# Graph attention, layer norm and five gated steps on a 1024-node graph: the prologue's tile loop, first layer norm and adjacency rounding rebuilt

**Profile.** The page is one execution under the profiler, slowest core; times in us unless marked ns, Lnnn a source line. Parts: engine busy times, 40 slices in busy tenths (PEclk is TensorE's granted clock), DMA queues, the critical chain, the costliest instruction groups (busy, mean ns, idle before and its releaser), DMA issues.

```text
span 122.7 us, 1769 instructions; the slowest of 8 cores (121.1 to 122.7 us)
## 1 busy us (share of the span) xinstructions
PE 110.8 (90%) x556; PEld 86.9 (71%) x556; DVE 76.9 (63%) x243; ACT 68.3 (56%) x148; POOL 55.8 (45%) x81
## 2 busy tenths in 40 slices
PE   6979698989895999999999999999999999999820
PEld 6958387877675677778777787778777787887610
DVE  0207899997886258862488624895238962379980
ACT  4016799969906366821578314783237742464680
POOL 3014435663968913492043930419504099645500
PEclk9999999999999999999999999999999999999995
DMA  3699998000000000000000000000000000000005
GB/s 34 178 292 267 326 347 312 27 0 0 3 0 3 5 0 0 0 3 0 0 0 0 5 0 0 0 0 0 0 0 0 5 0 0 0 0 0 0 0 171
DMA packets 2456, 6.07 MB, mean 49 GB/s; under 512 B 400, under 2 KB 1040, under 8 KB 2448
## 3 DMA queue, kind: packets, MB, share of 16 engines
q1 hardware_dynamic: 2304, 5.90, 15.9%
q10 hardware_dynamic: 144, 0.07, 0.2%
HBM read 5.44 MB, written 0.52 MB: 49 GB/s over the span
## 4 chain that ended last, share of the span: by engine, by line
PE 60%; ACT 14%; DMA 9%; DVE 8%; POOL 2%; issue 2%; SPq 2%; DVEq 0%; POOLq 0%
PE bank L982 27%; DMA adj_in<-adj_turned 9%; PE bank L991 8%; PE bank L995 7%; PE bank L992 7%; PE bank L1040 3%; PE bank L1032 2%; DVE nlogit L623 2%; ACT adjT L438 2%; PE bank L1028 2%; PE bank L1027 2%; ACT adjT L424 2%; ACT adj_in L557 1%; DVE g_lo L662 1%; ACT prob L434 1%
## 5 line engine op out<-in xcount | busy, mean ns | idle before, releaser
L982 PE MATMUL bank<-adjT,hN_hi 128*128 128x512 f32 x80 | 23.5, 403 | 1.7 <-ACT hN_hi L480 1.7
L982 PE MATMUL bank<-adjT,hN_lo 128*128 128x512 f32 x80 | 22.9, 402 | 0.0
L381 POOL TENSOR_TENSOR adj_in<-adj_in,hT 128x512 f32<-128x512 f32 x6 | 7.8, 1298 | 27.8 <-ACT adj_in L514 27.8
L982 PEld LDWEIGHTS bank<-adjT,hN_hi 128*128 128x128 f32 x80 | 14.5, 188 | 6.3 <-issue 2.5
L982 PEld LDWEIGHTS bank<-adjT,hN_lo 128*128 128x128 f32 x80 | 14.6, 188 | 3.1
L758 DVE TENSOR_TENSOR m_lo<-bank,m_hi 128x512 fp32r<-128x512 f32 x10 | 6.9, 688 | 11.5 <-ACT m_hi L501 11.5
L505 ACT ACTIVATE adj_in<-bank,bias 128x512 f32<-128x512 f32 x10 | 6.9, 689 | 11.7 <-PE bank L995 10.3
L991 PE MATMUL bank<-m_hi,gate_hi 128*128 128x512 f32 x29 | 12.3, 425 | 0.1
L501 ACT ACTIVATE m_hi<-bank 128x512 fp32r<-128x512 f32 x10 | 6.0, 599 | 10.7 <-PE bank L982 10.7
L932 PE MATMUL bank<-hs,prob 128*128 128x128 f32 x64 | 9.3, 288 | 2.4 <-POOL hs L341 2.0
L995 PE MATMUL bank<-m_lo,gate_hi 128*128 128x512 f32 x29 | 11.4, 395 | 0.0
(11 more groups left out here) (142 smaller groups left out, 243.1 us busy)
## 6 DMA issues: line engine op xcount, KB each, us to landing
adj_in<-adj_turned SPq DMA_DIRECT2D x8, 512.0 KB, 11.4
xT<-x_turned SPq DMA_DIRECT2D x1, 512.0 KB, 5.9
gate_in<-gate_w SPq DMA_DIRECT2D x1, 512.0 KB, 14.0
out<-adj_in SPq DMA_DIRECT2D x1, 256.0 KB, 2.3
head_in<-head SPq DMA_DIRECT2D x1, 128.0 KB, 5.8
out<-adj_in SPq DMA_DIRECT2D x1, 128.0 KB, 2.3
head_in<-head SPq DMA_DIRECT2D x1, 65.0 KB, 2.6
out<-adj_in ACTq DMA_DIRECT2D x1, 64.0 KB, 2.4
```

What stands on the lines that cost most here:

```text
L381: pool.tensor_tensor(rest[u], rest[u], before(n)[u][:], ALU.mult).then_inc(rest_ready[u], 1)
L982: i = pe.matmul(bM[o][:], part[k][:, q, :], adjT[:, k * HT + q, cols(o)], start=(first and part is parts[0] and q == 0), stop=(last and pa ...
```

**Old kernel.**

| | before |
|---|---|
| median of 3 runs | 124.41 us (124.38 to 124.59) |
| profiled execution, its own time | 124.61 us |
| its span on the slowest core | 122.7 us |
| TensorE busy | 110.8 us (90%) |
| VectorE busy | 76.9 us (63%) |
| ScalarE busy | 68.3 us (56%) |
| GpSimd busy | 55.8 us (45%) |

**Task.**

```python
# x: (8, 1024, 128), adj: (1024, 1024) of 0/1, symmetric
h  = x @ others_weight
u1, u2 = h @ a1, h @ a2
e  = u1[:, idx1] + u2[:, idx2]      # index pairs of the 1024 x 1024 grid
e  = where(e >= 0, e, 0.1 * e)
att = where(adj > 0, e, -9e15)
att = softmax(att, axis=1)
x  = layernorm(x + einsum('bik,bkl->bil', att, h) + x @ self_weight)
h  = x
for _ in range(5):                  # gated graph steps
    m  = adj @ h                    # m_in and m_out are the same here
    av = concatenate([m, m])
    u3 = h @ u3_w.T + u3_b
    z  = sigmoid(av @ w3_w.T + w3_b + u3)
    r  = sigmoid(av @ w4_w.T + w4_b + u3)
    hv = tanh(av @ w5_w.T + w5_b + (r * h) @ u5_w.T + u5_b)
    h  = (1 - z) * h + z * hv
return layernorm(x + h)
```

**Change tried.**

- The leaky step of the logits becomes one ScalarE Prelu each, from PSUM, in place of copies and VectorE instructions.
- The high part of the weighted h (g_hi) moves from ScalarE to GpSimd, and is computed from hs and prob.
- `deg` sums 513 elements, one of them -1, so that `extra` no longer needs `empty`; `empty` is found for two tiles at a time. The order of VectorE's small operations in the tile loop changes.
- The lower half of the adjacency is copied to its TensorE tensor by eight SBUF to SBUF DMAs in place of eight engine instructions. Two rows of 1024 are now 1040 elements apart.
- The deviation is a ScalarE Sqrt and a VectorE reciprocal in place of GpSimd's power; the Sigmoid table is loaded in step 0. The gate preparation on GpSimd comes in one piece.
- On TensorE, the order of the last products of the tile loop changes, and the first pass over the second half starts tile by tile.

```diff
     for t in range(NT):
-        sp.dma_start(adj_in[:, t, :], adj_turned[t * P:(t + 1) * P, :]).then_inc(adj_loaded[t], 16)
+        sp.dma_start(adj_in[:, t, 0:N], adj_turned[t * P:(t + 1) * P, :]).then_inc(adj_loaded[t], 16)
+    def turn_low(t):
+        sp.wait_ge(adj_loaded[t], 16)
+        sp.dma_start(adjT[:, t, 0:H].bitcast(F32), adj_in[:, t, 0:H]).then_inc(low_copied[t // HT], 16)
+    for t in range(HT):
+        turn_low(t)
     sp.dma_start(gate_in[:], gate_w).then_inc(gates_loaded, 16)
     sp.dma_start(bias_in[:], gate_b).then_inc(gates_loaded, 16)
+    for t in range(HT, NT):
+        turn_low(t)
...
+    pool.memset(adj_in[:, :, N:N + 1], -1.0).then_inc(const_ready, 1)
...
+    def weigh_high(t):
+        pool.wait_ge(hs_ready, t + 1)
+        pool.wait_ge(prob_ready, t + 1)
+        pool.tensor_scalar(g_hi[:, t, :], hs[:, t, :], prob[:, t, H:H + 1], 1.0, ALU.mult, ALU.mult)\
+            .then_inc(g_hi_ready, 1)
     for t in range(AHEAD):
         mark_absent(t)
     for t in range(NT):
-        if t == NT - 1:
-            add_gates()
-        elif t + AHEAD >= NT:
-            round_low(t + AHEAD - NT)
         scale_h(t)
+        weigh_high(t)
         if t + AHEAD < NT:
             mark_absent(t + AHEAD)
-    def first_deviation(u):
-        for p in range(2):
-            t = slice(u * HT + p * QT, u * HT + p * QT + QT)
-            pool.wait_ge(yve_ready[u], p + 1)
-            pool.tensor_tensor(yrs[:, t], yve[:, t], minus_half[:, t], ALU.pow).then_inc(yrs_ready[u], 1)
-        pool.wait_ge(minus_mean_ready[u], 1)
-        pool.wait_ge(yrs_ready[u], 2)
-        pool.tensor_tensor(nmr[:, t], minus_mean[:, t], yrs[:, t], ALU.mult).then_inc(nmr_ready[u], 1)
-    first_deviation(0)
+    add_gates()
     subtract_gates()
     round_gates()
-    first_deviation(1)
     split_gates()
...
-    def copy_row(t):
+    def row_logits(t):
         act.wait_ge(s_in_psum, t + 1)
-        act.activation(s_row[:, t, :], bV[t][:], ACT.Identity).then_inc(s_copied, 1)
+        act.activation(bV[t][:], bV[t][:], ACT.Prelu, scale=ALPHA, alpha=1.0 / ALPHA)\
+           .then_inc(row_logit_ready, 1)
+    def own_logits(k):
+        c = slice(2 * k, 2 * k + 2)
+        act.wait_ge(c_in_psum, k + 1)
+        act.activation(own_logit[:, c], bTiny[k][:, 0:2], ACT.Prelu, scale=ALPHA, alpha=1.0 / ALPHA)\
+           .then_inc(own_logit_ready, 1)
     def round_high(t):
         act.wait_ge(adj_loaded[t], 16)
-        act.activation(adjT[:, t, H:N], adj_in[:, t, H:N], ACT.Identity, accum_out=deg[:, t:t + 1])\
+        act.activation(adjT[:, t, H:N + 1], adj_in[:, t, H:N + 1], ACT.Identity, accum_out=deg[:, t:t + 1])\
            .then_inc(deg_ready, 1)
     def copy_h(half):
...
         act.activation(prob[:, t, :], nlogit[:, t, :], ACT.Exp, bias=nmax[:, t:t + 1], scale=-1.0,
                        accum_out=psum_[:, t:t + 1]).then_inc(prob_ready, 1)
-    def round_low(t):
-        act.activation(adjT[:, t, 0:H], adj_in[:, t, 0:H], ACT.Identity).then_inc(scalar_low_ready, 1)
-    def weigh_high(t):
-        act.wait_ge(weight_ready, t + 1)
-        act.activation(g_hi[:, t, :], h[:, t, :], ACT.Identity, scale=weight[:, t:t + 1])\
-           .then_inc(g_hi_ready, 1)
-    copy_row(0)
+    row_logits(0)
+    own_logits(0)
+    act.wait_ge(const_ready, 6)
     round_high(0)
     copy_h(0)
     round_high(1)
     exponentials(0)
+    own_logits(1)
     round_high(2)
-    copy_row(1)
     exponentials(1)
-    weigh_high(0)
+    row_logits(1)
     round_high(3)
     exponentials(2)
-    weigh_high(1)
     copy_h(1)
-    round_high(4)
-    exponentials(3)
-    weigh_high(2)
-    for t in range(4, NT):
+    for t in range(HT - 1, NT):
         if t + 1 < NT:
             round_high(t + 1)
         exponentials(t)
-        weigh_high(t - 1)
-    weigh_high(NT - 1)
-    for t in FIRST_SCALAR_ROUNDS:
-        round_low(t)
-    act.wait_ge(const_ready, 6)
-    act.activation(table_in[:, 1:2], minus_half[:, 0:1], ACT.Sigmoid)
-    for t in SCALAR_ROUNDS:
-        round_low(t)
+    act.activation(table_in[:, 0:1], eps[:], ACT.Sqrt)
+    def deviation(u, p):
+        t = slice(u * HT + p * QT, u * HT + p * QT + QT)
+        act.wait_ge(ymv_ready[u], p + 1)
+        act.activation(yve[:, t], ymv[:, t, 1], ACT.Sqrt, bias=eps[:]).then_inc(yve_ready[u], 1)
     def norm(u, dst, done):
         for q in range(QT, HT):
             t = u * HT + q
-            i = act.activation(dst(u, q), y0(t), ACT.Identity, bias=nmr[:, t:t + 1], scale=yrs[:, t:t + 1])
-        i.then_inc(done[u], 1)
+            act.activation(dst(u, q), y0(t), ACT.Identity, bias=nmr[:, t:t + 1], scale=yrs[:, t:t + 1])\
+               .then_inc(done[u], 1)
     def norm_second(u):
-        act.wait_ge(nmr_ready[u], 1)
+        act.wait_ge(nmr_ready[u], QT)
         norm(u, lambda u, q: hN_hi[u][:, q, :], first_hN_hi_ready)
         norm(u, lambda u, q: x1[:, u * HT + q, :], x1_ready)
-    norm_second(0)
+    def copy_input(u):
+        act.wait_ge(x1T_in_psum[u], 1)
+        act.activation(x1T[u][:], bC[u][:], ACT.Identity).then_inc(h_ready[u], 2)
+    deviation(0, 0)
+    deviation(0, 1)
     act.wait_ge(yT_in_psum, 1)
     act.wait_ge(all_empty_ready, 1)
     for p in range(2):
         act.activation(yT[:, part(p)], yT_psum[:, part(p)], ACT.Identity, bias=all_empty[:])\
            .then_inc(yT_ready, 1)
+    norm_second(0)
+    copy_input(0)
+    deviation(1, 0)
+    deviation(1, 1)
     norm_second(1)
-    for u in range(2):
-        act.wait_ge(x1T_in_psum[u], 1)
-        act.activation(x1T[u][:], bC[u][:], ACT.Identity).then_inc(h_ready[u], 2)
+    copy_input(1)
...
     for n in range(STEPS - 1):
         round_m(0, n)
+        if n == 0:
+            act.activation(table_in[:, 1:2], eps[:], ACT.Sigmoid)
...
-    def leaky_row(t):
-        dve.wait_ge(s_copied, t + 1)
-        dve.scalar_tensor_tensor(out=bV[t][:], in0=s_row[:, t, :], scalar=ALPHA, in1=bV[t][:],
-                                 op0=ALU.mult, op1=ALU.min).then_inc(row_logit_ready, 1)
-    def leaky_own(k):
-        c = slice(2 * k, 2 * k + 2)
-        dve.wait_ge(c_in_psum, k + 1)
-        dve.tensor_copy(c_raw[:, c], bTiny[k][:, 0:2]).then_inc(c_copied, 1)
-        dve.wait_ge(c_copied, k + 1)
-        dve.scalar_tensor_tensor(out=own_logit[:, c], in0=c_raw[:, c], scalar=ALPHA, in1=c_raw[:, c],
-                                 op0=ALU.mult, op1=ALU.min).then_inc(own_logit_ready, 1)
     def own_absent(t):
         c = slice(t, t + 1)
         dve.wait_ge(deg_ready, t + 1)
-        dve.tensor_scalar(c_absent[:, c], deg[:, c], 0.0, ABSENT, ALU.is_le, ALU.mult)\
+        dve.tensor_scalar(c_absent[:, c], deg[:, c], 0.0, ABSENT, ALU.is_lt, ALU.mult)\
            .then_inc(c_absent_ready, 1)
-    def own_logits(t):
+    def own_column(t):
         dve.wait_ge(c_absent_ready, t + 1)
         dve.wait_ge(own_logit_ready, t % HT // 2 + 1)
...
     def logits(t):
+        dve.wait_ge(absent_ready, t + 1)
         dve.wait_ge(c_col_ready, t + 1)
         dve.wait_ge(row_logit_ready, t // HT + 1)
-        dve.wait_ge(absent_ready, t + 1)
         dve.tensor_tensor_reduce(nlogit[:, t, 0:H], bV[t // HT][:], absent[:, t, :],
                                  1.0, nlogit[:, t, H:H + 1], ALU.add, ALU.min, nmax[:, t:t + 1])\
            .then_inc(logit_ready, 1)
-    def mark_empty(t):
-        c = slice(t, t + 1)
-        dve.wait_ge(logit_ready, t + 1)
-        dve.tensor_scalar(empty[:, c], nmax[:, c], ABSENT / 2, float(H), ALU.is_ge, ALU.mult)\
-           .then_inc(empty_ready, 1)
+    def mark_empty(k):
+        c = slice(2 * k, 2 * k + 2)
+        dve.wait_ge(logit_ready, 2 * k + 2)
+        dve.tensor_scalar(empty[:, c], nmax[:, c], ABSENT / 2, None, ALU.is_ge).then_inc(empty_ready, 1)
     def extras(t):
         c = slice(t, t + 1)
-        dve.wait_ge(empty_ready, t + 1)
-        dve.tensor_scalar(extra[:, c], deg[:, c], -1.0, empty[:, c], ALU.add, ALU.add)\
+        dve.wait_ge(c_absent_ready, t + 1)
+        dve.tensor_scalar(extra[:, c], c_absent[:, c], H / ABSENT, deg[:, c], ALU.mult, ALU.add)\
            .then_inc(extra_ready, 1)
     def totals(t):
         c = slice(t, t + 1)
+        dve.wait_ge(prob_ready, t + 1)
         dve.wait_ge(extra_ready, t + 1)
-        dve.wait_ge(prob_ready, t + 1)
         dve.tensor_scalar(total[:, c], prob[:, t, H:H + 1], extra[:, c], psum_[:, c], ALU.mult, ALU.add)\
            .then_inc(total_ready, 1)
...
     def weigh_low(t):
         dve.wait_ge(g_hi_ready, t + 1)
-        dve.wait_ge(h_copied, t // HT + 1)
+        dve.wait_ge(weight_ready, t + 1)
         dve.scalar_tensor_tensor(out=g_lo[:, t, :], in0=bH[t // HT][:, t % HT * D:t % HT * D + D],
                                  scalar=weight[:, t:t + 1],
                                  in1=g_hi[:, t, :].bitcast(F32), op0=ALU.mult, op1=ALU.subtract)\
            .then_inc(g_lo_ready, 1)
-    leaky_row(0)
-    leaky_own(0)
     own_absent(0)
-    own_logits(0)
+    own_column(0)
+    extras(0)
```

(201 more changed lines are left out.)

13 lines of the change are left out of this document (2 added, 11 removed).

**Forecast.** Waits through tile loop and two layer norms bound the kernel up to the first reset gate, then TensorE's steps. Loop 0.2, first product 1.0 and second-half gains bring the gate 1.95 us earlier: 124.4 - 2.0 = 122.4 us, range 121.2 to 123.8.

**After the run.** Faster: a run takes 2.6% less time than it did.

The changed kernel takes 121.62 us as the median of 4 runs, against 124.50 us for the kernel before beside it (median of 4). The ratio is 0.974, with a 95% interval of 0.970 to 0.978: 2.6% faster. In some executions the cores of one half of the chip run slower; these are left out of every ratio here (123.42 us, one of the four, among them), and the profile of the last experiment is one of them, so only a stretch is read from it that this does not touch.

What follows compares the result with a forecast made beforehand.

Steps and rivals of the forecast that it cites:

- Faster, by about 2.0 us: Whole kernel: 124.4 - 2.0 = 122.4 us; chance of faster by over 0.2% 0.88.
- The loop gives only about 0.2 us: Tile loop: up to 1.2 us possible, but last logits start at about the same time, leaving about 0.2 us.
- The wait for the next tile's degree: Tile loop: VectorE waits right after its logits, about 1.05 us of small operations behind; early turns wait for loads and ScalarE.
- About 1.0 us at the first graph product: Behind the loop: the first graph product, at 31.19 us before, gains about 1.0 us.
- Three reasons: First graph product: ScalarE rounds no five tiles, square root and reciprocal replace power, empty-row products come earlier; about 1.0 us together.
- The second half: Second layer norm: product, waiting 1.34 us, starts some 2.5 us earlier, m completes about 1.4 earlier; gate gains 1.95 us.
- The reset gate waits for the Sigmoid table load: Ahead of the first reset gate: the gate waits for the table load of 1.28 us, which now sits there.
- The copies queue behind the loads and land in time: Adjacency copies by DMA: they queue behind the adjacency loads and should land before their products; no size given.
- The way to slower: Tile loop: if Prelu and exponential need different tables, some three 1.28 us switches end at about 126 us; slower 0.09.
- The later steps keep what the prologue gains: After the first reset gate: TensorE's steps, left alone by the change, should keep the gate's 1.95 us gain.

Runs made afterwards that it cites:

- the last experiment: The changed kernel with only the layer norm's old form put back (GpSimd's power, old order, Sigmoid table at the tile loop's end): 0.990 of the kernel before.

**Why the prediction was right, and where its terms were wrong.**

**The main cause.** The kernel became 2.6% faster (2.9 us) because TensorE's idle time in the prologue fell from 4.3 to 1.1 us with the same work. The larger part lies between the first layer norm's statistics and the first reset gate: 14.71 us before and 12.88 after, on the mean of the 8 cores, out of 2.73 us by which the end comes earlier. In this stretch 1.36 us come from two changes that need each other: the norm's new form (ScalarE's square root in place of GpSimd's power, with ScalarE's reordered copies), and the adjacency's roundings taken off the engines. With the new tile loop and TensorE's new order in place, the kernel takes 0.988 of the time before with neither of the two, 0.990 with the copies only, 0.987 with the norm's new form only, and 0.974 with both; the stretch takes 14.24, 14.59, 14.12 and 12.88 us. TensorE's new order gives the other 0.47 us of the stretch, as it did when it was the only change (14.71 to 14.24). The tile loop gave most of the rest: the statistics start 0.71 us earlier.

**Faster, by about 2.0 us: right in direction, too small.** The predicted 122.4 us was 0.8 us above the measured 121.62, and its range of 121.2 to 123.8 held it. Most of the missing time is one term, the loop's.

**"The loop gives only about 0.2 us": this term was mis-sized.** The statistics behind the loop start 0.71 us earlier on the cores' mean (27.98 to 27.27, good to about 0.25 us by the spread of the cores, an estimate) and by as much on the slowest core, the last logits 0.48 us on the mean. The prediction counted 1.80 us for a turn. The trace after has 1.60 and 1.73 us in turn where no load is waited for. Of the 0.22 us a turn that this is below 1.89, on the average, 0.11 us come from VectorE's first small operation: it no longer reads the minimum of the logits, and starts 0.67 us after them and not 0.78 (read from the rows, not tried by itself). Finding `empty` for two tiles at once saves a part of the rest, as a turn without it is 0.13 us shorter than one with it. Putting VectorE's old order back, with `empty` for each tile and the rest of the change in, brought the turn back to 1.89 us and cost 0.6 us by the ratios and 1.13 us at the end on the profiles' mean. The wait for the next tile's degree, which the prediction feared in the early turns, is there (15.82 us, 0.37 us long), and the last tile's load holds the loop again at 22.61 us on the slowest core, but both cost less than the shorter turn gives. Something is also given back at the loop's start: on the cores' mean the first logits start at 10.68 to 11.14 us in all kernels with the new loop, and at 10.35 to 10.54 us in those with the old one.

**About 1.0 us at the first graph product: near in size (1.27 us on the slowest core), but by luck.** Of the 1.27 us the loop gives 0.71, for which the prediction had 0.2; the changes behind the loop give only 0.56, from 2.46 to 1.90 us between the statistics and the product. Three reasons were given. Taking the roundings off ScalarE does nothing alone: with the copies as the only change the ratio is 0.999. TensorE's earlier empty-row products do almost nothing: with its new order alone, statistics to first product is 2.39 us (28.44 to 30.83) against 2.46 before. The third, square root and reciprocal in place of the power, is the rest of the shorter distance: 0.30 and 0.17 us stand where the power's 0.71 and an addition of 0.17 us on VectorE stood, and the distance falls to 1.90 us. It needs the first reason, though: with three roundings ahead of the square root this starts at 29.58 us, 0.9 us after its variance is ready, and the distance is 2.75 us or more.

**The second half: right, and nearly in size.** The wait of 1.34 us for the second norm is gone, as predicted. The product starts 3.27 us earlier (2.5 predicted), m's rounding 1.90 (1.4 predicted) and the gate 2.57 (1.95 predicted). The loop again makes most of these differences: without its 0.71 us they are 2.56, 1.19 and 1.86 us, and without the 0.2 us that the prediction gave the loop its figures are 2.3, 1.2 and 1.75 us. What the prediction did not name is ScalarE's order: it copies yT ahead of its own share of the first norm, so the second norm starts sooner, and x1T ahead of the second norm, so hT_lo is ready. With the norm's old form the product with hT_lo waited 0.28 us again. Undoing TensorE's tile-by-tile order alone brought a wait of 1.39 us back but cost only 0.4 us at the gate, as the reset sum then no longer waited (0.28 us) for m's low part.

**The reset gate waits for the Sigmoid table load: right.** It runs from 39.48 to 40.76 us and the gate starts at 40.88; the last product of its sum starts at 40.24 and ends at 40.74, so the load costs about 0.1 us. The Trainium skill (ScalarE: Activation LUTs, What ACT_TABLE_LOAD costs) states about 1283 ns for the load and about 1380 ns of drain with it. The load agrees with the 1.28 us here, but no drain shows: ScalarE's row ahead of the load ends at 39.46 us, and the row behind it starts at 40.77.

**The copies queue behind the loads and land in time: right as far as it mattered.** No product waits for them. With the copies held back until the last load, last logits came 0.26 us earlier on the cores' mean, which is not clear of the spread between cores, and the time did not change measurably (ratio 0.976 against 0.974). Between 17.0 and 26.6 us the DMA engines are full (share 1.00, before 0.45), and VectorE's logits take 0.74 us as before. By the Trainium skill (SBUF — State Buffer, SBUF: two separate sides) engines and DMAs reach SBUF through separate ports and do not slow each other; the trace agrees.

**The way to slower, a table load at each switch between Prelu and the exponentials, did not occur.** ScalarE's Prelu and exponentials alternate in the loop with no table load between them.

**The later steps keep what the prologue gains: right.** From the first reset gate to the end it is 79.2 us before and 79.0 after on the cores' mean.

**What to carry to other kernels.**

A unit in the chain of waits may hide a second path that ends almost with it: the roundings on ScalarE hid one that ends 0.03 us earlier (GpSimd's `nmr` at 31.71 us, ScalarE's norm at 31.74). Before pricing its removal, look up when the other inputs of the waiting instruction are ready. Moving the square root to ScalarE and clearing ScalarE's queue were worth nothing measurable one by one and 1.4% together, so parts of a change should be tested both alone on the old kernel and alone taken out of the new one. In a loop bound by one in-order engine, put behind an instruction with a reduced result an operation that doesn't read it.

**What the runs showed of the hardware that was not expected.**

- A VectorE operation that waits for the logits and reads their minimum starts 0.78 us after their start, one that does not 0.67 us. With the rest of the order and `empty` for two tiles at a time, turns take 1.60 and 1.73 us in place of 1.89.
- VectorE's 128 x 256 subtraction with two SBUF inputs takes 0.42 us (32.04 us of the kernel before), and 0.90 us at 37.47 us, beside a GpSimd subtraction from 37.09 to 38.08. It lay on no path that set the end.
- The start of the tile loop varies by over 1 us between the cores of one execution: in the kernel before the first logits, which wait for the first adjacency load, start between 9.95 and 11.23 us. That kernel passes most of it on, as its last logits follow 13.36 to 13.82 us behind its first on every core.
- With loop, TensorE's order, copies and the norm's old form, GpSimd stands idle for 0.49 or 0.50 us between its second power and the next operation, on all eight cores; in five other kernels with the power it is 0.14 us. This is the whole 0.35 us by which the stretch from statistics to gate is longer there (14.59 against 14.24 us). Its cause is open.
- Left open as well: the 0.2 us by which the stretch from the gate to the end is shorter after the change. It was not tried by itself.
